# Second attention of a two-attention block: steps of one key head and 256 queries, four score banks, and the last dense work tile by tile inside the attention's program block

## The edit

A step is now half a unit: one key head and 256 of the 512 queries. There are eight steps of 16 score banks (128 keys x two heads x 256 queries) and 16 max banks (128 queries x 512 keys). Four PSUM banks are a ring that ScalarE empties (scores, turned maxima, the dense work's turned rows and hidden parts), three a ring that VectorE empties (max banks, output rows, projections), and one holds the accumulator. The high part of the distance table and both its corners are one joined table, `Dj`, added in one product of 160 columns; the lower parts (`Dl`) stay apart. The first unit's loads now all stand in the projection's block. The last dense block is gone: its work is in the attention's plan, one tile of 128 rows at a time, two tiles (256 queries) while the last step runs, with GpSimd taking their roots, and two behind it.

```diff
-B_BANKS = [(kt, g) for kt in range(QT) for g in range(GB)]
-B_MAX = [(qt, g, kh) for kh in range(2) for qt in range(OT) for g in range(GB)]
+QH = 2 * P
+B_STEPS = [(u, qh) for u in range(UB) for qh in range(2)]
+B_BANKS = [(kt, gp) for kt in range(QT) for gp in range(2)]
+B_MAX = [(c, t, g) for c in range(2) for t in range(2) for g in range(GB)]
+NSB, NSTEP = len(B_BANKS), len(B_STEPS)
+NBANK = NSB * NSTEP
 NMAX = len(B_MAX)
-B_AHEAD = 7
+B_AHEAD, B_LAG = 7, 3
+F_PARTS = [(0, 2), (2, 4), (4, 5)]
+LAST_TILES = [NBANK - 7, NBANK - 4, NBANK + 9, NBANK + 13]
+
+def make_b_plan():
+    plan = [(-40 + j, "max", 0, j) for j in range(NMAX)] + [(-2, "turn max", 0, 0)]
+    for n in range(NSTEP):
+        lo = NSB * n
+        plan += [(lo + k, "score", n, k) for k in range(NSB)]
+        plan += [(lo + 4 * i + 3 + B_LAG + 0.2, "values", n, i) for i in range(4)]
+        plan.append((lo + NSB - 1 + B_LAG + 0.3, "cols", n, 0))
+        plan.append((lo + NSB - 1 + B_LAG + 2.4, "O", n, 0))
+        plan.append((lo + NSB - 1 + B_LAG + 3.4, "weigh", n, 0))
+        if n:
+            first = lo - NSB - B_AHEAD
+            plan += [(max(0, first) + j * (lo - B_AHEAD - max(0, first)) / NMAX + 0.5, "max", n, j) for j in range(NMAX)]
+            plan.append((lo - B_AHEAD + 2.5, "turn max", n, 0))
+    for t, base in enumerate(LAST_TILES):
+        for d, tag in ((0, "datt"), (1.5, "dproj"), (2, "dstat"), (2.2, "droot"), (5.5, "dnorm"), (6.5, "drows"), (8, "dhid0"),
+                       (8.4, "dhid1"), (8.8, "dhid2"), (9, "dsq0"), (9.4, "dsq1"), (9.8, "dsq2"), (11, "dlayer")):
+            plan.append((base + d, tag, t, 0))
...
+                def scores(n, k):
+                    u, qh = B_STEPS[n]
+                    kt, gp = B_BANKS[k]
...
+                    if kt < OT and kt // 2 == qh:
+                        if kt % 2:
+                            add(out[:, :, 0:P], ka, q[:, :, 0:P], True)
+                            add(out[:, :, P:QH], kb, q[:, :, P:QH])
+                            last = add(out[:, :, P - 32:QH], identb[:], Dj[p][:, 1, z, 2 * gp:2 * gp + 2, 0:P + 32])
+                        else:
+                            add(out, kb, q, True)
+                            last = add(out[:, :, 0:P + 32], identb[:], Dj[p][:, 1, z, 2 * gp:2 * gp + 2, 32:192])
+                        for s in range(2):
+                            last = add(out[:, 0, P * (kt % 2):P * (kt % 2) + P], identb[:], Dl[p][:, z, s, gp, :])
...
-                    for g in range(GB):
-                        last = nc.tensor.matmul(psum[32 * g:32 * g + 32, 5 + u % 2, :], V[p][:, kt, :],
-                                                probs[:, (GB * kt + g) % NP, :], start=(kt == 0), stop=True,
-                                                skip_group_check=True)
+                    for kt in (2 * i, 2 * i + 1):
+                        for g in range(GB):
+                            pr = probs[:, (NSB * n + 2 * kt + g // 2) % NP, QH * (g % 2):QH * (g % 2) + QH]
+                            last = nc.tensor.matmul(psum[32 * g:32 * g + 32, ACC, 0:QH], V[u % NBUF_B][:, kt, :], pr,
+                                                    start=(kt == 0), stop=True, skip_group_check=True)
...
+    def hidden(self, te, t, c, out, sem):
+        lo, hi = F_PARTS[c]
+        for f in range(lo, hi):
+            for k in range(2):
+                last = self.nc.tensor.matmul(out[:, P * (f - lo):P * (f - lo + 1)], self.G["wfc"][:, k, P * f:P * f + P],
+                                             self.xnT[:, t % 2, P * k:P * k + P], start=(k == 0), stop=(k == 1))
+        last.then_inc(sem, 1)
...
-            attention_b(nc, m.sem, G, I, S)
-        dense_stage(nc, m.sem, G, I, S, G["XR"], G["ATTB"], OT, PER, "attb", "w_o", "b_o", out)
+            attention_b(nc, m.sem, G, I, S, out)
```

More of the change, by code:

```diff
@@ new lines @@
+F_PARTS = [(0, 2), (2, 4), (4, 5)]
[17 more added lines that the diff above has]
+            plan.append((base + d, tag, t, 0))
+    plan.append((NBANK + B_LAG + 0.5, "root table", 0, 0))
+    return sorted(plan, key=lambda e: e[0])
@@ L2220, in b_buffers @@
+B_PLAN = make_b_plan()
+B_ACT_RING = ("score", "turn max", "datt", "drows", "dhid0", "dhid1", "dhid2")
+B_DVE_RING = ("max", "O", "dproj", "dlayer")
+BA_ITEMS = [e[1:] for e in B_PLAN if e[1] in B_ACT_RING]
+BD_ITEMS = [e[1:] for e in B_PLAN if e[1] in B_DVE_RING]
 def b_buffers(m, sems):
@@ L2223, in b_buffers @@
     return {
-        "Q": [m.sb(f"B_Q{p}", [P, GB, HALF], BF16) for p in R],
+        "Q": [m.sb(f"B_Q{p}", [P, 2, GB, QH], BF16) for p in R],
         "Kb": [m.sb(f"B_Kb{p}", [P, N], BF16) for p in R],
@@ L2297, in attention_b @@
+def attention_b(nc, sems, G, I, S, out_rows):
     with ExitStack() as ctx:
@@ new lines, in _ @@
+                for n in range(1, NSTEP):
+                    max_rows(n)
+                    u, qh = B_STEPS[n]
+                    if qh == 0 and u - 1 + NBUF_B < UB:
+                        sp.wait_ge(s_pv, NSB * n)
+                        b_tables(sp, I, BB, u - 1 + NBUF_B)
+                        b_operands(sp, S, BB, u - 1 + NBUF_B)
+                for t in range(OT):
+                    sp.wait_ge(s_dr, d_at["dlayer", t, 0])
+                    sp.dma_start(out_rows[P * t:P * t + P, :], XR[:, t, :]).then_inc(s_out, 16)
@@ L2357, in _, with into_act, into_dve @@
+                sp.wait_ge(s_out, 16 * OT)
             @block.tensor
             def _(te):
+                def into_act(e):
+                    wait(te, s_ar, a_at[e] - RING_A)
+                    return act_slot(e)
+                def into_dve(e):
+                    wait(te, s_dr, d_at[e] - RING_D)
+                    return dve_slot(e)
                 def add(out, stationary, moving, start=False):
                     return nc.tensor.matmul(out, stationary, moving, start=start, stop=True, skip_group_check=True)
[L2362 to L2375, removed]
-                    else:
[L2377 to L2401, removed]
-                    else:
[L2403 to L2407, removed]
-                    last.then_inc(s_st, 1)
@@ L2422, in turn_max @@
-                def turn_max(u):
-                    te.wait_ge(chain.sem, chain.at(u, "lo"))
-                    wait(te, s_xf, u)
-                    for s in range(2):
-                        last = nc.tensor.transpose(turned[0:GB * OT, P * s:P * s + P], mxs[:, s, :], identb[:])
-                    last.then_inc(s_x, 1)
-                def turn_output(u, out):
-                    te.wait_ge(s_oc, u + 1)
-                    for j in range(OT):
-                        last = nc.tensor.transpose(out[:, P * j:P * j + P], osb[:, u % 2, P * j:P * j + P], ident[:])
-                    last.then_inc(s_r, 1)
@@ L2469, in _, with max_scores @@
-                for at, tag, u, i in B_PLAN:
-                    if at >= NSB * UB:
-                        stream(tag, u, i)
+                def max_scores(n, j):
+                    u, qh = B_STEPS[n]
+                    c, t, g = B_MAX[j]
+                    p, z = u % NBUF_B, min(2 * qh + t, 1)
+                    if j == 0 and qh == 0:
+                        te.wait_ge(s_ld[p], 16 * (B_LOADS * (u // NBUF_B + 1) + (3 if p == 0 else 0)))
+                        te.wait_ge(s_tab[p], 16 * B_TABLES * (u // NBUF_B + 1))
+                    out = into_dve(("max", n, j))
+                    q = Q[p][:, qh, g, P * t:P * t + P]
+                    both = Kb[p][:].rearrange("p (h c k) -> p h c k", h=2, c=2)[:, :, c, :]
+                    if qh > c or (qh == c and t):
+                        last = add(out, q, both, True)
+                    elif qh == c:
+                        add(out[:, 0:P], q, Kb[p][:, QH * c:QH * c + P], True)
+                        add(out[:, P:QH], q, Ka[p][:, QH * c + P:QH * c + QH])
+                        last = add(out[:, QH:], q, both[:, 1])
+                    else:
+                        add(out[:, 0:QH], q, Ka[p][:, QH * c:QH * c + QH], True)
+                        last = add(out[:, QH:], q, both[:, 1])
+                    if qh == c and t == 0:
+                        last = add(out[:, 0:P + 32], identb[:], Dj[p][:, 0, z, g, 32:192])
+                    elif qh == c:
+                        last = add(out[:, P - 32:QH], identb[:], Dj[p][:, 0, z, g, 0:P + 32])
+                    elif qh == 0 and t == 1:
+                        last = add(out[:, 0:32], identb[:], c0)
+                    elif qh == 1 and t == 0:
+                        last = add(out[:, QH - 32:QH], identb[:], c1)
+                    if qh == 0 and t == 0 and c == 1:
+                        last = add(out[:, 2 * QH - 32:2 * QH], identb[:], seam_before_q)
+                    if qh == 1 and t == 1 and c == 0:
+                        last = add(out[:, QH:QH + 32], identb[:], seam_after_q)
+                    last.then_inc(s_df, 1)
@@ new lines, in values @@
+                def values(n, i):
+                    u, qh = B_STEPS[n]
```

(179 more changed lines are left out.)

292 lines of the change are left out of this document (165 added, 127 removed).

## The computation

```python
# x: [4, 1024, 256]
x = x + attn_a(layernorm(x))                 # sparse attention, 32 heads of 8: not touched
x = x + ffn(layernorm(x))                    # not touched
x = x + attn_b(layernorm(x))
x = x + ffn(layernorm(x))
# attn_b: 16 heads of 16 on 4 key heads; per head
qk   = q @ k.T / sqrt(16) - slope[h] * abs(i - j)
qk   = where(abs(i - j) <= 32 or i < 64 or j < 64, -1e9, qk)
out  = softmax(qk) @ v;   attn_b = concat(out) @ Wo + bo
# ffn: square(relu(x @ w_fc.T)) @ w_proj.T, hidden size 640, all float32
```

## The kernel as it stood

| | before |
|---|---|
| median of 3 runs (lowest to highest) | 799.68 us (797.6 to 820.31) |
| profiled execution: time, span of its slowest core (4) | 797.79 us, 796.3 us |
| spans of the eight cores | 791.0 to 796.3 us |
| mean granted clock of TensorE, share of full speed | 0.875 to 0.900 |
| busy over the span: PE, DVE, ACT, POOL | 648.3, 468.3, 377.9, 153.8 us |
| last dense block, its chain of waits from the first turn to the last add | 757.97 to about 793.7 us |

### Its profile

One profiled execution on the slowest core, in us unless ns is written; L12 is line 12 of the kernel. 1 busy time (PEld: TensorE's weight loads), 2 busy tenths in 40 slices (PEclk: granted clock), 3 DMA queues, 4 the chain that ended last, 5 costly groups with the idle time before them and its releaser, 6 DMA issues. The chain is left out here.

```text
span 796.3 us, 19463 instructions; the slowest of 8 cores (791.0 to 796.3 us)
## 1 busy us (share of the span) xinstructions
PE 648.3 (81%) x6434; PEld 354.4 (45%) x6452; DVE 468.3 (59%) x944; ACT 377.9 (47%) x718; POOL 153.8 (19%) x407
## 2 busy tenths in 40 slices
PE   2981769988899889999899998885573799998667
PEld 2430445544556445564444443442532355453246
DVE  3473776687776987759787760101453977772042
ACT  1232023633654557546467777763241056666611
POOL 1045012324343223322122222422000000000000
PEclk9885555766999999999899999998876699999969
DMA  7767529231323224203022000003602202000000
GB/s 176 141 143 133 84 54 241 46 62 31 65 32 59 48 35 64 36 1 49 2 36 37 2 2 3 2 2 69 129 11 85 69 2 67 27 2 1 1 0 27
DMA packets 43625, 41.36 MB, mean 52 GB/s; under 512 B 11378, under 2 KB 38780, under 8 KB 42890
## 3 DMA queue, kind: packets, MB, share of 16 engines
q1 hardware_dynamic: 43466, 40.09, 24.9%
q0 software_dynamic: 64, 0.04, 0.1%
HBM read 29.19 MB, written 5.77 MB: 44 GB/s over the span
## 5 line engine op out<-in xcount | busy, mean ns | idle before, releaser
L1225 ACT ACTIVATE A_probs<-A_psum 128x512 f32<-128x512 f32 x384 | 216.1, 598 | 141.8 <-PE A_psum L1009 138.1
L1313 DVE TENSOR_REDUCE A_max<-A_psum 128x1 f32<-128x768 f32 (+6 forms) x172 | 175.7, 1044 | 49.6 <-PE A_psum L1009 48.9
L1009 PE MATMUL A_psum<-A_Q,A_K 114*128 114x512 bf16 x288 | 102.3, 397 | 9.4 <-ACT A_probs L1225 5.8
L1009 PE MATMUL A_psum<-A_K,A_Q 112*128 112x512 bf16 (+8 forms) x384 | 98.9, 353 | 10.6 <-DVE A_max L1313 7.9
L2512 DVE TENSOR_REDUCE B_max<-B_psum 128x1 f32<-128x512 f32 x128 | 80.8, 685 | 22.6 <-PE B_psum L2360 19.0
L2494 ACT ACTIVATE B_probs<-B_psum 128x512 f32<-128x512 f32 x128 | 71.9, 596 | 43.7 <-PE B_psum L2360 43.1
L1009 PE MATMUL A_psum<-A_probs,Vf 128*32 128x256 f32 (+1 forms) x1280 | 83.2, 380 | 3.7 <-POOL A_probs L1471 1.6
L1471 POOL TENSOR_SCALAR_AFFINE_SELECT A_probs<-A_probs 128x256 f32<-128x256 f32 (+1 forms) x96 | 49.0, 514 | 168.7 <-ACT A_probs L1225 165.3
L1009 PEld LDWEIGHTS A_psum<-A_probs,Vf 128*32 128x32 f32 x1280 | 35.8, 113 | 42.4 <-issue 30.0
L2360 PE MATMUL B_psum<-B_Kb,B_Q 128*128 128x512 bf16 (+3 forms) x118 | 43.2, 366 | 12.2 <-PEq L2005 10.2
L1009 PEld LDWEIGHTS A_psum<-A_K,A_Q 96*128 96x128 bf16 (+3 forms) x384 | 31.2, 103 | 49.3 <-issue 37.6
(11 more groups left out here) (294 smaller groups left out, 1010.7 us busy)
## 6 DMA issues: line engine op xcount, KB each, us to landing
qd<-p_split SPq DMA_DIRECT2D x8, 384.0 KB, 7.9
A_Q<-qd SPq DMA_DIRECT2D x16, 192.0 KB
B_Dk<-in_b_dk SPq DMA_DIRECT2D x8, 384.0 KB
A_Q<-qd SPq DMA_DIRECT2D x16, 128.0 KB
A_Qc<-qd SPq DMA_DIRECT2D x8, 192.0 KB
A_KW<-A_K SPq DMA_DIRECT2D x12, 120.0 KB, 4.7
X<-in_x SPq DMA_DIRECT2D x4, 256.0 KB, 4.5
rope_q<-in_rope_q SPq DMA_DIRECT2D x1, 1024.0 KB, 14.3
```

Source lines behind the costliest of these rows:

```text
L1009: return nc.tensor.matmul(out, stationary, moving, start=start, stop=True, skip_group_check=True)
L1225: nc.scalar.activation(probs[:, e % NP, :], src, ACT.Exp, scale=SCALE_A).then_inc(s_ar, 1)
L1313: op = nc.vector.reduce_max(dst, src, AX)
```

## Expected

TensorE was taken to bound the mixed stretch: scores from near 628 us, 93 us mixed to 721, last scores to 739, 38 us dense to near 777; the median some 3 us above the span. Predicted 779 us, 8 in 10 between 768 and 793.

## On the chip

New time over old: 1.0074, so slower.

The changed kernel takes 804.44 us (median of 13 runs, 799.7 to 834.32), the kernel before 799.03 us beside it (13 runs). The ratio is 1.0074, 95% interval 1.0059 to 1.0089: 0.7% slower, where 779 us and a gain were forecast. All ratios here compare undisturbed runs alone, medians are over all runs, so the two need not agree to the last digit.

The account below looks back on a forecast made before the run.

Parts of the forecast that it names:

- Most of it hidden, since the plan turns maxima four and a half banks ahead: Each step's wait for its maxima's trip through TensorE, ScalarE, the DMA and back: expected mostly hidden by the plan's lead.
- strongest way to the slower side: The eight steps' waits for their maxima's trips: the seven after the first, showing in full, add 28 us; slower by over 2% 0.08.
- all trips in full: The seven maxima trips after the first, none hidden: 28 us on top, 807 us.
- Mixed stretch, 93 us: Scores and max banks together, 105 score and 112 max banks, 4 us off for identity products: 93 us, to 721.
- 0.91 us a pair: TensorE's time for a score bank with a max bank in the old mixed stretch, from 640 to 721 us.
- Scores 10 us earlier: Start of the attention: the first step needs 16 reductions, not 32, so scores start near 628 us, 10 us earlier.
- Last 23 score banks at 0.62 us, and 4 us of projections, 18 us: Scores left without max banks, four banks to write ahead into, plus two tiles' projections: to 739 us, before 753.
- Dense work 38 us: Behind the last scores: four tiles' hidden and layer products, two projections and norm chain gaps, 38 us, before 43.
- 128-column float32 products: In the last dense work: dearer per column than the 256-column ones of 437 ns; hidden and layer products about 27 us.

## Looking back

### Why the prediction was wrong

The measured time, 804.44 us, lies 25 us above the forecast of 779 and outside its range, on the other side of the kernel before. The main cause is that TensorE waits for the maxima's rows, the row maxima that a DMA writes into the query operand before a step's scores can start: 18.6 us on the mean of the cores, where the kernel before waited 0.2, and at the lower clock for nearly 6 us behind one of these waits. With three edits to those trips alone (the last unit's loads behind the fourth step's rows, the third unit's operands behind the first step's, maxima made 9 banks ahead) the waits fell to 5.2 us and the ratio to before from 1.0074 to 0.9964 (0.9938 to 0.9989), some 9 us. That is less than the 13.4 us of waits that went, and TensorE's waits for VectorE's split maxima grew by 4.4 us at the same time.

By stretches the 25 us are 14 in the stretch where scores and max banks are mixed, 5 in the dense work, 4 ahead of the first scores, 2.8 in the start of the attention and 1 in the last scores, less 2.2 us that this execution's projections ended earlier.

- **"Most of it hidden, since the plan turns maxima four and a half banks ahead": the step that failed.** The prediction named this trip as its strongest way to the slower side, priced it at up to 28 us for the seven steps behind the first, and put it aside by the plan's distance alone. It did not ask what else stands in the same DMA queue. Before, a unit's rows had a whole unit, some 29 us, between them, and the last unit's 13 loads fitted in (issued at 668.7 to 677.9 us, the next rows only at 694.9). With two steps to a unit the next rows are due 14 us after the last, and 17 loads that take 10.4 us to issue fell right ahead of the fourth step's. One wait of 7.05 us came of it and an estimated 2.8 us at half clock behind it, on top of smaller waits of 0.2, 2.0 and 1.3 us in other steps. The time came out near the 807 us that the prediction gave for all trips in full, but that is chance: the seven later trips gave 10.7 us of waits and not 28, and the rest came from other terms.
- **Mixed stretch, 93 us: measured 107.0.** TensorE's rate was well judged and slightly better: from one copy of turned maxima to the next it takes 13.8 us for 16 pairs (645.81 to 659.59 us), where the kernel before took 14.7 (635.9 to 724.1 us for six times 16). The 14 us are 9.3 us of waits for rows, the 2.8 us of half clock, and the slow start at a clock of 0.75 from 630 to 640 us, which had been counted at full speed. (The 96 max banks that the prediction counted in the old mixed stretch are 89, as seven had run ahead of the first scores; its 0.91 us a pair holds for these 89.) With the three edits the stretch took 98.1 us; of the 5 us above 93 some 4.7 are new waits for VectorE's split maxima, one of 0.4 to 1.2 us in each of the seven later steps.
- **Scores 10 us earlier: measured 5.8.** Half the reductions did go, but the trip behind them, taken at about 4 us, was 9.0 us from the joined maxima to the first scores (622.4 to 631.4 us), where the kernel before has some 6 (633.2 to 639.2). The first rows landed in 5.14 us behind the loads of two units; with one of these units' loads issued behind them they took 1.78, and scores started 3.3 us earlier. This trip also is 7.9 of the 18.6 us of waits, since the changed plan puts none of the next step's max banks ahead of the first scores. The kernel before did seven there and waited at most 0.4 us; what putting them back would give was not measured. Besides, TensorE starts 2.8 us later after the last projection product (14.3 us against 11.5): the first unit's loads, now twice as many for the queries, all stand ahead of it. That wait was in no term of the sum; no run changed it.
- **Last 23 score banks at 0.62 us, and 4 us of projections, 18 us: measured 19.2.** Close. Four banks took the waits for ScalarE from 10 to at most 0.2 us.
- **Dense work 38 us: measured 43.1, so nothing gained on 43.5.** The prediction blamed 128-column float32 products; at full clock they are hardly dearer (2.47 us for one tile's hidden products, against 4.55 for two tiles' at 256 columns in the kernel before). The loss is the order: the last two tiles ran one behind the other, TensorE stood some 2.2 us three times between 776 and 790 us and ran at 0.51 there, so that the same products took 4.60 us. With the last tile's work set close behind the third's, on top of the three edits, that part took 38.0 us and the kernel 0.9905 (0.9860 to 0.9950) of before, against 0.9964 (0.9938 to 0.9989) without; these intervals touch, and the gain rests on the trace. As it was, the tile by tile order lost in the traces against the old block: with the block put back the last scores took 15.8 us instead of 19.2 and the rest 42.7 instead of 43.1. In time this is 1.0052 against 1.0074, with intervals that overlap.

What stays open: the time with the first of the three edits alone (1.0075, with 1.0047 to 1.0103, though its trace, of its fastest run, is 5 us shorter in the mixed stretch); and the wait of 1.6 to 2.2 us at the seventh step in the changed kernel, where rows took 3.84 us to land with next to no other traffic, and which was gone on every core with the dense work put back as a block. The split of the three edits' 9 us among them rests on traces, not on timed runs.

### What to carry to other kernels

Where a step is made half as long, list what each of its round trips shares a queue with, and compare the issue time of the bulk loads (0.6 us each here) with the new distance between trips: small transfers that TensorE waits for go ahead of bulk loads that are due a unit later. Where a trip cannot be made shorter, check that the plan still has work to put under it: seven max banks did this in the kernel before, and none in the changed one. Price a wait of TensorE with what its clock takes behind it, and a serial tail by where its gaps fall: with the last two tiles side by side the same work was 4.5 us shorter. Work moved under another stage is a gain only if that stage has room on the same engine; here 3.4 us went in and 0.4 came out.

### What the runs showed of the hardware

- A transfer of 2 KB rows took 1.78 us to land with little ahead of it in its queue, 5.14 us behind two units' operand loads and 6.70 us behind one unit's tables and operands. At the seventh step it took 3.84 us with next to no other traffic, for a reason that no run shows.
- Behind a wait of 7.05 us TensorE was granted 0.54 for 6 us while it was busy all the time; three waits of 2.1 to 2.2 us with short work between them went with 0.51 over 12 us. Waits of 1.3 and 2.0 us amid full stretches left 1.00 and 0.91 over the 20 us around them.
- 512 value products of 256 columns cost about as much as 256 of 512 columns (35.1 and 34.1 us).
